# Slots of 64 rows in two column tiles, in place of slots of 128 rows, for the 64 routed experts of one layer

**Profiler page.** The page is one execution under the profiler, slowest core; times in us unless marked ns, Lnnn a source line. Parts: engine busy times, 40 slices in busy tenths (PEclk is TensorE's granted clock), DMA queues, the critical chain, the costliest instruction groups (busy, mean ns, idle before and its releaser), DMA issues. The chain is left out here.

```text
span 2618.3 us, 33881 instructions
## 1 busy us (share of the span) xinstructions
PE 2448.4 (94%) x11143; PEld 1621.9 (62%) x11143; DVE 1159.3 (44%) x2835; ACT 746.1 (28%) x1460; POOL 711.3 (27%) x710
## 2 busy tenths in 40 slices
PE   5897969999999999999999999999999999689998
PEld 4465547756756755476675665766666666457775
DVE  8723965545534546544253243445333333640002
ACT  0322433323433323143152251342122222112121
POOL 0462755415515500001001001011355553201110
PEclk9897979999999998999999999999999999889999
DMA  3122036426416512110111101100799875638885
GB/s 86 46 69 69 1 107 187 128 65 201 137 47 205 150 73 76 36 57 22 42 49 52 60 1 54 49 5 16 244 358 338 286 257 181 157 133 302 314 297 206
DMA packets 87950, 337.78 MB, mean 129 GB/s; under 512 B 28490, under 2 KB 28618, under 8 KB 79854
## 3 DMA queue, kind: packets, MB, share of 16 engines
q1 hardware_dynamic: 47819, 244.26, 27.0%
q0 software_dynamic: 39968, 91.37, 11.8%
HBM read 333.35 MB, written 38.55 MB: 142 GB/s over the span
## 5 line engine op out<-in xcount | busy, mean ns | idle before, releaser
L86 PE MATMUL ps<-W,HT 128*128 128x320 f32 (+2 forms) x1048 | 353.6, 484 | 2.0 <-ACT HT L2699 1.2
L86 PE MATMUL ps<-XT,W 128*128 128x250 f32 (+1 forms) x1200 | 333.9, 434 | 3.5 <-ACT XT L1420 1.6
L86 PEld LDWEIGHTS ps<-XT,W 128*128 128x128 f32 x1200 | 228.4, 193 | 105.9 <-issue 21.2
L1150 PE MATMUL ps<-XN,W 128*128 128x512 f32 x498 | 261.5, 608 | 3.8 <-ACT GT L1472 2.6
L86 PEld LDWEIGHTS ps<-W,HT 128*128 128x128 f32 (+1 forms) x1048 | 191.1, 191 | 117.4 <-issue 67.5
L1856 POOL TENSOR_TENSOR H<-H,RB 125x512 f32<-125x512 f32 x40 | 50.6, 1267 | 723.8 <-DVE XN L2179 611.6
L2529 POOL DMA_INDIRECT result_rows<-KT,LOGC x108 | 110.3, 1021 | 265.4 <-DVE KT L3222 211.9
L86 PEld LDWEIGHTS ps<-HT,W 128*128 128x128 f32 x1088 | 126.3, 195 | 8.8 <-issue 7.7
L1288 PEld LDWEIGHTS ps<-P,QT 128*128 128x128 f32 x672 | 92.9, 201 | 57.1 <-issue 57.1
L86 PE MATMUL ps<-HT,W 128*128 128x128 f32 x1088 | 126.5, 278 | 0.8 <-DVE HT L3202 0.8
L1126 POOL DMA_INDIRECT XT<-node_rows,LOGC x81 | 77.3, 954 | 182.2 <-DMA node_rows<-V 122.3
(11 more groups left out here) (606 smaller groups left out, 4324.3 us busy)
## 6 DMA issues: line engine op xcount, KB each, us to landing
W<-in_L_ffn_Wgud SPq DMA_DIRECT2D x92, 896.0 KB
W<-in_L_ffn_w SPq DMA_DIRECT2D x36, 2048.0 KB, 8.1
W<-in_L_gnn_Wqkv SPq DMA_DIRECT2D x4, 3072.0 KB, 10.0
W<-in_L_gnn_W SPq DMA_DIRECT2D x5, 2048.0 KB, 24.1
W<-in_L_gnn_Wm SPq DMA_DIRECT2D x4, 2048.0 KB, 8.1
W<-result_rows SPq DMA_DIRECT2D x5, 1344.0 KB
RB<-in_L_gnn_rows SPq DMA_DIRECT2D x24, 256.0 KB, 3.7
W<-in_L_ffn_Wd_rest SPq DMA_DIRECT2D x92, 64.0 KB
```

Of the source, the lines that this page charges most:

```text
L86: last = nc.tensor.matmul(out, lhs(k), rhs(k), start=(k == 0), stop=(k == nk - 1))
L1150: nc.tensor.matmul(b.ps[:, n % PR, :], b.EAT[:, t * 128:(t + 1) * 128], We[layer], start=True, stop=True)\
```

**Timings so far.**

- time, median of 3 runs: 2621.76 us
- span of the profiled execution: 2618.3 us
- PE busy: 2448.4 us, 94%
- PEld busy: 1621.9 us, 62%
- VectorE (DVE) busy: 1159.3 us, 44%
- ScalarE (ACT) busy: 746.1 us, 28%
- GpSimd (POOL) busy: 711.3 us, 27%
- DMA: 337.78 MB, mean 129 GB/s

**Computes.**

```python
scores = sigmoid(xf @ router_w.T)
biased = scores + bias_corr
# 4 of 8 groups of experts by their best score, then the 6 best experts in them
_, topk_idx = top_k(masked, 6)
w = take_along_axis(scores, topk_idx, axis=1)
w = w / (w.sum(axis=-1, keepdims=True) + 1e-20)
combine = zeros((S, 64)).at[rows, topk_idx].add(w)
g = einsum('sc,ech->seh', xf, Wg)          # Wg, Wu: 64 x 512 x 160
u = einsum('sc,ech->seh', xf, Wu)
h = silu(g) * u
routed = einsum('seh,ehc->sc', combine[:, :, None] * h, Wd)   # Wd: 64 x 160 x 512
out = shared + routed
```

**Change tried.** Slots have 64 rows in place of 128, and there are 122 of them. Two slots, u and 61 + u, share a pass: rows 0 to 63 of the transposed block belong to one and rows 64 to 127 to the other, each in a column tile of 64 columns of the array with its own weights. There are 61 passes for 92. A slot whose number is not below the number of slots in use has its loads switched off by a condition, from a second table, `slot_used`. The numbers of the second halves are spread (`order`), so that the empty ones lie evenly among the passes. The weight ring keeps 8 homes, now for 4 passes. In a pass the down matmul comes one step after gate and up in place of two, and the hidden transpose comes ahead of the next gate and up matmuls.

```diff
@@ l2_experts_block @@
-            for sl in range(r.early):
-                r.load_weights(sp, sl)
+            sp.wait_ge(s["used"], 1)
+            for u in range(r.early):
+                for h in range(2):
+                    r.load_weights(sp, u, h)
...
+            nc.gpsimd.iota(order_int[:, 0:NU], pattern=[[1, NU]], base=0, channel_multiplier=0).then_inc(s["order"], 1)
+            nc.gpsimd.iota(order_int[:, NU:NH - 1], pattern=[[1, NU // 4], [NU // 4, 4]], base=NU, channel_multiplier=0)\
+                .then_inc(s["order"], 1)
...
             for j in range(T * K):
                 pe.wait_ge(s["place_hot"], 2 * (j + 1))
-                nc.tensor.matmul(b.ps[:, 7, 0:NS], place_hot[j % RING], slot_value[j % RING],
-                                 start=(j == 0), stop=(j == T * K - 1)).then_inc(s["table_mm"], 1)
+                for h in range(2):
+                    last = nc.tensor.matmul(b.ps[64 * h:64 * h + 64, 7, 0:NU], place_hot[j % RING],
+                                            slot_value[j % RING][:, NU * h:NU * (h + 1)], start=(j == 0),
+                                            stop=(j == T * K - 1), tile_position=(0, 64 * h))
+                last.then_inc(s["table_mm"], 1)
...
+            dve.wait_ge(s["expert"], 1)
+            c.link(v.tensor_scalar(b.slot_weight[:, 0:NH], b.ps[:, 4, 128:128 + NH], float(NE), None, ALU.is_lt))
+            v.tensor_copy(r.slot_used, b.slot_weight[:, 0:NH]).then_inc(s["used"], 1)
@@ class ExpertSlots @@
-    WR, RR, GR, GU, early = 8, 4, 8, KD * 320, 4
+    WR, RR, GR, GU, early = 8, 2, 8, KD * 320, 2
...
-    def load_weights(self, sp, sl):
-        u, q = sl % self.WR, 32 * (sl % 4)
+    def load_weights(self, sp, u, h):
+        sl, home, q = self.ns * h + u, (2 * u + h) % self.WR, 32 * (u % 4)
         e = self.expert(sp, sl)
-        sp.dma_start(self.w_all[u], self.weights("L2_ffn_Wgud", e)).then_inc(self.w_in[u], 16)
-        sp.dma_start(self.w_rest[sl // 4 % self.RR][q:q + 32], self.weights("L2_ffn_Wd_rest", e))\
-            .then_inc(self.rest_in[sl // 4 % self.RR], 16)
+        used = sp.value_load(self.slot_used[0:1, sl:sl + 1], min_val=0, max_val=1)
+        sp.dma_start(self.w_all[home], self.weights("L2_ffn_Wgud", e), cond=used).then_inc(self.w_in[home], 16)
+        sp.dma_start(self.w_rest[u // 4 % self.RR][q:q + 32, 512 * h:512 * (h + 1)], self.weights("L2_ffn_Wd_rest", e),
+                     cond=used).then_inc(self.rest_in[u // 4 % self.RR], 16)
@@ l2_routed_blocks @@
+            for u in range(r.early, NU):
+                if 2 * u >= WR:
+                    sp.wait_ge(s["d_mm"], u - WR // 2 + 1)
+                if u >= 4 * RR:
+                    sp.wait_ge(s["y_mm"], 4 * (u // 4 - RR + 1))
+                for h in range(2):
+                    r.load_weights(sp, u, h)
...
-                matmul_rows(nc, b.ps[:, 1 + sl % 2, 0:2 * HE], lambda k: xT[sl % 2][:, k, :],
-                            lambda k: Wgu[sl % WR][:, k, :], KD).then_inc(s["gu_mm"], 1)
+                for h in range(2):
+                    pe.wait_ge(w_in[(2 * u + h) % WR], 16 * ((2 * u + h) // WR + 1))
+                if u >= 2:
+                    pe.wait_ge(s["h_ready"], 2 * (u - 1))
+                for k in range(KD):
+                    for h in range(2):
+                        last = nc.tensor.matmul(b.ps[HALF[h], 1 + u % 2, 0:2 * HE], xT[u % 2][:, k, HALF[h]],
+                                                Wgu[(2 * u + h) % WR][:, k, :], start=(k == 0), stop=(k == KD - 1),
+                                                tile_position=(0, 64 * h))
+                last.then_inc(s["gu_mm"], 1)
...
-                nc.tensor.matmul(b.ps[:, 4 + sl % 4, :], hT[sl % 4], r.w_down[sl % WR], start=True, stop=False)\
-                    .then_inc(s["d_mm"], 1)
+                for h in range(2):
+                    last = nc.tensor.matmul(b.ps[HALF[h], 4 + u % 4, :], hT[u % 4][:, HALF[h]],
+                                            r.w_down[(2 * u + h) % WR], start=True, stop=False, tile_position=(0, 64 * h))
+                last.then_inc(s["d_mm"], 1)
...
+                    for h in range(2):
+                        last = nc.tensor.matmul(b.ps[HALF[h], 4 + q, :], restT[g % 2][group, HALF[h]],
+                                                r.w_rest[g % RR][group, 512 * h:512 * (h + 1)], start=False, stop=True,
+                                                tile_position=(32 * q, 64 * h))
+                    last.then_inc(s["y_mm"], 1)
...
+            for u in range(NU + 1):
+                if u + 1 < NU:
+                    rows_transposed(u + 1)
+                if u:
+                    hidden_transposed(u - 1)
+                    if ends_group(u - 1):
+                        rest_transposed((u - 1) // 4)
+                if u < NU:
+                    gate_up(u)
+                if u:
+                    down(u - 1)
+                    if ends_group(u - 1):
+                        rest_down((u - 1) // 4)
@@ kernel @@
-    for i, (ne, k, ns) in enumerate(((64, 6, 92), (8, 2, 17))):
-        assert ns * 128 >= k * N + ne * 127 - 127
+    for i, (ne, k, ns, size) in enumerate(((64, 6, 61, 64), (8, 2, 17, 128))):
+        assert ns * 128 // size >= (k * N + ne * (size - 1)) // size
```

More of the change, by code:

```diff
@@ L2275, in l2_experts_block @@
                    "slots", "first_mm", "first", "behind", "placed", "expert_mm", "expert", "place_hot", "table_mm", "node",
-                   "row", "down_mm", "added", "numbered", "values", "cleared")
+                   "row", "down_mm", "added", "numbered", "values", "cleared", "order", "used")
     r.w_in = p.sems(*(f"f2_w_in{u}" for u in range(r.WR)))
@@ L2303, in l2_experts_block @@
     first, ends = lf[0:NE, 1158:1159], lf[0:NE, 1160:1161]
[L2304 to L2307, removed]
+    diag, behind = lf[0:NE, 1216:1216 + NE], lf[0:NE, 1280:1280 + NH]
+    place_hot = [lf[0:R, 1408 + 64 * i:1472 + 64 * i] for i in range(RING)]
+    slot_value = [lf[0:R, 1792 + 128 * i:1792 + 128 * i + NH] for i in range(RING)]
+    order, order_int = lf[:, 2560:2560 + NH], lf[:, 2752:2752 + NH].bitcast(I32)
+    row_float = lf[:, 2912:2912 + NU]
     tops, idx, idxf = b.top_val, b.top_idx, b.top_idxf
@@ L2380, in _ @@
             pe.wait_ge(s["behind"], 1)
-            nc.tensor.matmul(b.ps[:, 4, 128:128 + NS], b.ones[0:NE, :], behind, start=True, stop=True)\
+            nc.tensor.matmul(b.ps[:, 4, 128:128 + NH], b.ones[0:NE, :], behind, start=True, stop=True)\
                 .then_inc(s["expert_mm"], 1)
@@ L2467, in _ @@
             dve.wait_ge(s["counted"], 1)
-            c.link(v.tensor_scalar(slots, b.ps[0:NE, 4, 0:1], 127.0, None, ALU.add))
+            c.link(v.tensor_scalar(slots, b.ps[0:NE, 4, 0:1], 63.0, None, ALU.add))
             c.link(v.tensor_copy(slots_int, slots))
-            c.link(v.tensor_scalar(slots_sh, slots_int, 7, None, ALU.arith_shift_right))
+            c.link(v.tensor_scalar(slots_sh, slots_int, 6, None, ALU.arith_shift_right))
             v.tensor_copy(slots, slots_sh).then_inc(s["slots"], 1)
             dve.wait_ge(s["slots"], 1)
+            dve.wait_ge(s["order"], 3)
+            c.mark(v.tensor_copy(order, order_int))
             dve.wait_ge(s["first_mm"], 1)
             c.link(v.tensor_copy(first, b.ps[0:NE, 4, 2:3]))
-            v.tensor_scalar(diag, b.ident[0:NE, 0:NE], first, 128.0, ALU.mult, ALU.mult).then_inc(s["first"], 1)
+            v.tensor_scalar(diag, b.ident[0:NE, 0:NE], first, 64.0, ALU.mult, ALU.mult).then_inc(s["first"], 1)
             c.link(v.tensor_tensor(ends, first, slots, ALU.add))
-            v.tensor_scalar(behind, b.iota[0:NE, 0:NS], ends, None, ALU.is_ge).then_inc(s["behind"], 1)
+            v.tensor_scalar(behind, order[0:NE, :], ends, None, ALU.is_ge).then_inc(s["behind"], 1)
             dve.wait_ge(s["placed"], 1)
@@ L2492, in _ @@
                     dve.wait_ge(s["table_mm"], j - RING + 1)
-                v.tensor_scalar(place_hot[j % RING], b.iota[0:R, 0:128], in_slot[:, j:j + 1], None, ALU.is_equal)\
+                v.tensor_scalar(place_hot[j % RING], b.iota[0:R, 0:64], in_slot[:, j:j + 1], None, ALU.is_equal)\
                     .then_inc(s["place_hot"], 1)
-                v.tensor_scalar(slot_value[j % RING], b.iota[0:R, 0:NS], slot[:, j:j + 1], value[:, j:j + 1],
+                v.tensor_scalar(slot_value[j % RING], order[0:R, :], slot[:, j:j + 1], value[:, j:j + 1],
                                 ALU.is_equal, ALU.mult).then_inc(s["place_hot"], 1)
             dve.wait_ge(s["table_mm"], T * K)
-            c.link(v.tensor_scalar(row_float, b.ps[:, 7, 0:NS], float(NOWHERE), None, ALU.add))
-            v.tensor_copy(b.slot_row[:, 0:NS], row_float).then_inc(s["row"], 1)
+            c.link(v.tensor_scalar(row_float, b.ps[:, 7, 0:NU], float(NOWHERE), None, ALU.add))
+            v.tensor_copy(b.slot_row[:, 0:NU], row_float).then_inc(s["row"], 1)
             dve.wait_ge(s["row"], 1)
```

(133 more changed lines are left out.)

19 lines of the change are left out of this document (12 added, 7 removed).

**Estimate beforehand.** Weight bytes (283 us) were the largest of three close limits, with SyncE 264 and TensorE 250, so the routed stage was taken as 290 us. 2621.8 - 73 + 2 (slot table) = 2551 us, range 2520 to 2605 us.

**Outcome.** Change in run time: -1.6%.

| | before | after |
|---|---|---|
| time, median | 2622.14 us (4 runs, 2620.39 to 2628.12) | 2580.85 us (4 runs, 2576.90 to 2583.43) |
| span of the profiled execution | 2618.3 us | 2576.8 us |
| PE busy in the span | 2448.4 us | 2364.9 us |
| DMA | 337.78 MB | 321.08 MB |
| routed stage, start of the first transpose to start of the last down matmul | 1866.9 to 2228.0: 361.1 us | 1869.5 to 2186.2: 316.7 us |

The ratio after/before is 0.9837, with a 95% interval from 0.9825 to 0.9849: 41 us or 1.6% less. The prediction was 2551 us, 71 us less, in a range of 2520 to 2605 us: the time lies in the range, 30 us above the predicted value.

A forecast was written before the change was run, and what follows sets the result against it.

The forecast's parts named there:

- Column tiles side by side: Routed stage on TensorE: two 64-column tiles run at the same time, so a pass keeps its 3.95 us.
- The change of tiling: Each routed-stage pass on TensorE: changing the tiling twice adds an estimated 0.15 us, so 61 x 4.1 = 250 us.
- Bytes: Routed-stage weight loads: about 90 of 122 slots fetch 0.98 MB each; about 101 MB at 358 GB/s take 283 us.
- SyncE: Issuing the routed stage's loads: 1.64 us per slot plus an estimated 0.6 us for register loads, 118 x 2.24 = 264 us.
- Adding the limits: Routed stage: with limits of 250, 283 and 264 us close together, 290 us was taken, 73 us less than before.
- The slot table: Before the routed stage: twice the matmuls and a few more VectorE steps cost 2 us more.
- The strongest way to the other side: Routed stage: column tiles run one after the other, a pass about 7.1 us, stage 433 us, kernel about 2694 us; slower 0.14.

**Why the prediction was right on the range and wrong on the size.**

**Main cause of what was measured.** 61 passes take the place of 92, at nearly the same length on TensorE: two column tiles of the array work at the same time. 61 passes of 4.12 us are 251 us, and where neither SyncE nor the bytes held it the routed stage took 261.3 us, for 361.1 us before. It came to 316.7 us, since the weights were late, and they were late mainly because SyncE, which issues the loads, needed 4.75 us for the two slots of a pass while TensorE needed 4.12 us. With the experts and the slots in use fixed in the program, so that SyncE read no registers and skipped nothing, and with the same bytes, the kernel took 2537.3 us for 2580.9 us and the stage 273.7 us: 43 of the 55 us. With only half of the weights' bytes besides, it took 2523.9 us and the stage 261.3 us, the other 12 us. Halving the bytes alone, with SyncE unchanged, took the stage only to 297.5 us.

**Column tiles side by side: right.** The prediction took from four row tiles that column tiles would overlap as well and a pass would grow from about 3.95 to 4.1 us. The trace has 4.12 us. It holds with the order of instructions that the change has, alternating between the tiles; with four matmuls of one tile and then four of the other, gate, up and down took 4.29 us for 3.16 us and the kernel 2593.5 us.

**The change of tiling: about half of what was measured.** An estimated 0.15 us per pass was added for it. A pass without the second down matmuls went from 3.56 us, from start to start in these rows of the kernel before, to 3.86 us:

```profile
1969.06 2.32 PE L86 MATMUL ps<-W,HT 128*128 128x320 f32 x8
...
1972.62 2.32 PE L86 MATMUL ps<-W,HT 128*128 128x320 f32 x8
```

That is 0.30 us more, in a pass with twice as many instructions. The Trainium skill, "TensorEngine Tiling (Array Packing)", section "Key Properties", says that a change of mode drains the engine; the runs here don't separate the drain from the rest. The pass still came out at the predicted length, since the prediction started from the stage's mean, 3.95 us, which has the stage's start and end in it: four passes in the middle of the stage took 15.58 us before, 3.90 us each.

**Bytes: the term was mis-sized.** The prediction counted about 90 slots in use, 101 MB and 283 us at 358 GB/s, and made this the limit. 75 slots are in use: the stage moved 88 MB, which at 358 GB/s are 246 us. 3,750 rows fill 58.6 slots, so 16.4 slots' worth of places are open where the prediction had counted on 32, half a slot for each of 64 experts. Half an open slot for each expert would fit experts with many slots each; here an expert has 58.6 rows on average, nearly one slot of 64. How many rows each one has was not read out, so why it came to 16.4 is not shown. The DMA engines were 0.79 busy, not full. That skipping is worth much was right: with all 122 slots fetched the kernel took 2651.7 us, 70 us more, with the DMA engines full at 355 GB/s.

**SyncE: seen, and ranked too low.** The prediction gave it 2.24 us per slot, skipped ones included, 264 us in all, and called it close. It was occupied for 280 us, 2.37 us per slot, the longest of the three limits; a slot that is skipped cost it 1.9 us for 2.4 us. Leaving out the condition and its register load for the first halves alone gave 2564.8 us, 15 us less.

**Adding the limits: the step that failed.** The prediction took the largest of three limits, 283 us, and added 7 us because they lie close together. The largest was SyncE's 280 us, and the stage was 37 us longer than that: 6.4 us before SyncE's first weight load, 9.2 us behind its last, and 21 us in which SyncE waited for TensorE to free a home. With half of the weights' bytes SyncE waited for no home, and the stage was 6.6 + 283 + 7.9 = 297.5 us. The waits arise since the limits stand in one chain: a down matmul frees two homes, SyncE needs about 4 us to issue two slots' loads, the second lands 6 to 8 us later, and only then can the matmuls four passes on start. TensorE waited for weights once in four passes, before the passes for which two slots are fetched and not one. The longest of these waits was 4.2 us, and the granted clock behind it was 0.50, so that 16 records took 4.53 us for 2.37 us. On TensorE's side the loss was 40.7 us of idle time before the gate and up matmuls, and 16 us in which these ran slower: busy 162 us, for 146 us in the kernel with experts and slots fixed and half of the weights' bytes.

**Luck in the number.** The bytes were sized too high and what comes on top of the largest limit too low, and the two errors partly cancel. With 75 slots counted, the same sum would have taken SyncE's 264 us as the largest limit, 271 us for the stage and about 2532 us for the kernel: 49 us too low, where the prediction was 30 us too low.

**The slot table: not settled.** 2 us were added for twice the matmuls and more VectorE steps. The table's matmuls took 11.6 us for 12.0 us, and the stage started 2.6 us later; but kernels with this same table started it from 1.4 us earlier to 2.8 us later than the kernel before.

**The strongest way to the other side** was that column tiles run one after the other, at 2694 us. It did not happen; even with the order turned to one tile after the other the kernel stayed below the time before. (The prediction's 2.15 us for gate and up ends where the hidden transpose starts, at 1966.43 us, and not at the down matmul's start at 1966.54 us.)

What stays open: no run had a longer ring with SyncE unchanged, so how much of the 43 us more homes would bring was not tried. Nor was it tried to place the second slots in use in another way than in every fourth pass. The price of the register load and that of the condition were not separated.

**What to carry to other kernels.**

When a change puts more work into each pass, list what a pass then asks of the queue that feeds it, instructions included. Before, one slot's 1.64 us on SyncE lay hidden under a pass of 3.9 us; two slots with two register loads and two conditional loads each, 4.75 us together, did not fit under a pass of 4.1 us. A slot whose loads were skipped by a condition saved its bytes, but cost SyncE 1.9 us for 2.4 us. Where several limits feed one another through a ring, expect more than the largest of them: here 246, 251 and 280 us gave 317 us. Add what lies ahead of the first load and behind the last, look at the passes that ask for more than the mean, and count in that matmuls behind a wait can run at the lower clock.

**What the runs showed of the hardware that had not been expected.**

- Two column tiles of 128x64 in float32 ran at full overlap when their instructions alternated (16 records of 320 columns in 2.37 us, four matmuls over the whole array 2.32 us), and only in part when four matmuls of one tile preceded four of the other (gate, up and down 4.29 us for 3.16 us).
- The two loads of a slot, switched off by their condition, cost SyncE 1.9 us with their register loads, and 2.4 us when they were made; with neither register nor condition they took 0.9 us (2020.53 to 2021.40 us in the kernel with experts and slots fixed in the program).
- After a wait of 4.2 us TensorE's granted clock was 0.50 for the next 4.5 us, and 1.00 in the next pass.
